# Two-layer graph network: node-stage transfers split at multiples of 16 partitions, spherical rows in groups of 128 and 74, zero fills held back

## The edit

In three places the partitions or the order of transfers change. Transfers of 125 partitions (`xs`, `q0_tab`, `kv0_tab`, `h1_tab`, `q1_tab`, `out`) are issued as two, of 112 and of 13 partitions; the tables `carry0_tab` and `carry1_tab` grow to 128 x 25 rows and are filled and read with 128 partitions. The spherical rows are handled as a group of 128 and a group of 74 partitions, and all but whole multiples of 16 of it go in a transfer of their own. In the start stage 6 of the 32 zero fills of `q0_edge` are issued once `near` is in and the others once the rows of the edge lists are in (before: 4 at once, the others at the head of the next block); the layer norm of `x` moves ahead of the wait for `near`; `q0_tab` is stored ahead of `kv0_tab` and has a semaphore of its own; the first group of tile counts is 2 columns instead of 5.

```diff
+def even(a, b):
+    cut = a + (b - a) // 16 * 16
+    return [(lo, hi) for lo, hi in ((a, cut), (cut, b)) if lo < hi]
...
-            n_groups = [(a, min(a + 5, NJ + 1)) for a in range(0, NJ + 1, 5)]
+            n_groups = [(0, 2)] + [(a, min(a + 5, NJ + 1)) for a in range(2, NJ + 1, 5)]
...
-                    sp.dma_start(xs[:, :, :], x.rearrange("(p j) d -> p j d", j=NJ)).then_inc(x_in, 16)
-                    sp.wait_ge(pad_set, 1)
-                    for k in range(4):
-                        sp.dma_start(*fills[k]).then_inc(filled[k], 16)
+                    for a, b in even(0, NP):
+                        sp.dma_start(xs[a:b, :, :], x.rearrange("(p j) d -> p j d", j=NJ)[a:b]).then_inc(x_in, 16)
+                    sp.wait_ge(near_in, 32)
+                    for k in range(6):
+                        need(sp, filled[k % 4], 16 * (k // 4))
+                        sp.dma_start(*fills[k]).then_inc(filled[k % 4], 16)
...
                     step = Chain(dve, down_steps)
+                    dve.wait_ge(x_in, 32)
+                    layer_norm(dve, step, xs[:, :, :], cen[:, :, :], sq[:, :, :], st, var1, std1, 1)
                     dve.wait_ge(near_in, 32)
...
-                    for k in range(4, len(fills)):
+                    sp.wait_ge(rows_in, 64)
+                    for k in range(6, len(fills)):
...
-                    act.dma_start(kv0_tab.rearrange("(p j) d -> p j d", j=NJ), kvq[:, :, 0:2 * D]).then_inc(tabs, 16)
-                    act.dma_start(q0_tab[0:N, :].rearrange("(p j) d -> p j d", j=NJ), kvq[:, :, 2 * D:3 * D]).then_inc(tabs, 16)
+                    for a, b in even(0, NP):
+                        act.dma_start(q0_tab[0:N, :].rearrange("(p j) d -> p j d", j=NJ)[a:b], kvq[a:b, :, 2 * D:3 * D])\
+                           .then_inc(q0_put, 16)
+                    for a, b in even(0, NP):
+                        act.dma_start(kv0_tab.rearrange("(p j) d -> p j d", j=NJ)[a:b], kvq[a:b, :, 0:2 * D])\
+                           .then_inc(tabs, 16)
...
-                    pool.wait_ge(tabs, 64)
+                    pool.wait_ge(q0_put, 48)
...
-            SG = NST // 2
-            sh_rows = [sb(f"sh_rows{g}", [SG, ST, S], F32, ph) for g in range(2)]
+            sh_groups = [(0, P), (P, NST)]
+            LEFT = NST - P
+            sh_rows = [sb(f"sh_rows{g}", [P, ST, S], F32, ph) for g in range(2)]
...
-                        sp.dma_start(sh_rows[0][:, :, :], a[0:SG * ST, :].rearrange("(p e) s -> p e s", p=SG))\
+                        sp.dma_start(sh_rows[0][:, :, :], a[0:P * ST, :].rearrange("(p e) s -> p e s", p=P))\
                           .then_inc(sh_rows_in, 16)
-                        sp.dma_start(sh_rows[1][0:NST - 1 - SG, :, :],
-                                     a[SG * ST:last_full, :].rearrange("(p e) s -> p e s", e=ST)).then_inc(sh_rows_in, 16)
+                        for lo, hi in even(P, NST - 1):
+                            sp.dma_start(sh_rows[1][lo - P:hi - P, :, :],
+                                         a[lo * ST:hi * ST, :].rearrange("(p e) s -> p e s", e=ST)).then_inc(sh_rows_in, 16)
...
-                    for g in range(2):
+                    for g, (first, end) in enumerate(sh_groups):
                         sp.wait_ge(sh_parts_set, g + 1)
-                        sp.dma_start(sh_tab[g * SG:(g + 1) * SG], sh_parts[:, 0:4, :]).then_inc(sh_put, 16)
-                        sp.dma_start(sh_last_tab[g * SG:(g + 1) * SG, :], sh_parts[:, 4, :]).then_inc(sh_put, 16)
                         sp.wait_ge(sh_split_set, g + 1)
-                        sp.dma_start(sh_split_tab[g * SG:(g + 1) * SG], sh_split[:, :, :].bitcast(F32)).then_inc(sh_put, 16)
+                        for lo, hi in even(first, end):
+                            rows = slice(lo - first, hi - first)
+                            sp.dma_start(sh_tab[lo:hi], sh_parts[rows, 0:4, :]).then_inc(sh_put, 16)
+                            sp.dma_start(sh_last_tab[lo:hi, :], sh_parts[rows, 4, :]).then_inc(sh_put, 16)
+                            sp.dma_start(sh_split_tab[lo:hi], sh_split[rows, :, :].bitcast(F32)).then_inc(sh_put, 16)
                     sp.wait_ge(h1_ready, 1)
-                    sp.dma_start(h1_tab.rearrange("(p j) d -> p j d", j=NJ), cen[:, :, :]).then_inc(tab3, 16)
+                    for a, b in even(0, NP):
+                        sp.dma_start(h1_tab.rearrange("(p j) d -> p j d", j=NJ)[a:b], cen[a:b, :, :]).then_inc(tab3, 16)
...
-                    sp.dma_start(car[:, :, :], carry1_tab[0:N, :].rearrange("(p j) d -> p j d", j=NJ)).then_inc(car_got, 16)
+                    sp.dma_start(car[:, :, :], carry1_tab.rearrange("(p j) d -> p j d", j=NJ)).then_inc(car_got, 16)
                     sp.wait_ge(x_ready, 1)
-                    sp.dma_start(out.rearrange("(p j) d -> p j d", j=NJ), xs[:, :, :]).then_inc(out_sem, 16)
-                    sp.wait_ge(out_sem, 16)
+                    for a, b in even(0, NP):
+                        sp.dma_start(out.rearrange("(p j) d -> p j d", j=NJ)[a:b], xs[a:b, :, :]).then_inc(out_sem, 16)
+                    sp.wait_ge(out_sem, 32)
```

More of the change, by code:

```diff
@@ L137, in gnn @@
         sum0_edge = dram("sum0_edge", (NTR * P, F0))
-        carry0_tab = dram("carry0_tab", (N + 1, F0))
+        carry0_tab = dram("carry0_tab", (P * NJ, F0))
         h1_tab = dram("h1_tab", (N, D))
@@ L153, in gnn @@
         sum1_edge = dram("sum1_edge", (NTR * P, F2))
-        carry1_tab = dram("carry1_tab", (N + 1, F2))
+        carry1_tab = dram("carry1_tab", (P * NJ, F2))
         bank = [ctx.enter_context(nc.psum_tensor(f"bank{k}", [P, 512], F32)) for k in range(8)]
@@ L253, in gnn @@
             tiles_ready, tiles_got, start_ready = sem("tiles_ready"), sem("tiles_got"), sem("start_ready")
+            q0_put = sem("q0_put")
             q_scat, first_set, first_got, first_put = sem("q_scat"), sem("first_set"), sem("first_got"), sem("first_put")
@@ L314, in _ @@
                         act.dma_start(a, b).then_inc(w0_in, 16)
+                    roots(act, st, var1, std1, 1)
                     for a, b in loads:
@@ L521, in _ @@
                 def _(sp):
-                    for k in range(4, len(fills)):
+                    sp.wait_ge(rows_in, 64)
+                    for k in range(6, len(fills)):
                         sp.wait_ge(filled[k % 4], 16 * (k // 4))
                         sp.dma_start(*fills[k]).then_inc(filled[k % 4], 16)
-                    sp.wait_ge(tabs, 64)
+                    sp.wait_ge(tabs, 48)
                     sp.wait_ge(first_got, 16 * 7)
@@ L555, in _ @@
                                              ACT.Copy).then_inc(tpose_out, 1)
-                    act.dma_start(q0_tab[N:N + 1, :], zrow[0:1, 0, :]).then_inc(tabs, 16)
+                    act.dma_start(q0_tab[N:N + 1, :], zrow[0:1, 0, :]).then_inc(q0_put, 16)
                     act.dma_start(q1_tab[N:N + 1, :], zrow[0:1, 0:2, :].rearrange("p a d -> p (a d)")).then_inc(tabs, 16)
-                    roots(act, st, var1, std1, 1)
                     for g, (a, b) in enumerate(hT_groups):
@@ L619, in _ @@
                     dve.tensor_copy(first_i[0:NT - 6 * P, 6:7], dst_r[0:NT - 6 * P, 6, 0:1]).then_inc(first_set, 1)
-                    dve.wait_ge(x_in, 16)
-                    layer_norm(dve, step, xs[:, :, :], cen[:, :, :], sq[:, :, :], st, var1, std1, 1)
                     dve.tensor_scalar(cen[:, :, :], cen[:, :, :], 0.0, None, ALU.max).then_inc(h_ready, 1)
@@ L825, in _ @@
                         b = min(a + 7, NJ)
-                        sp.dma_start(carry0_tab[0:N, :].rearrange("(p j) d -> p j d", j=NJ)[:, a:b, :],
-                                     zq[0:NP, 0:(b - a) * F0].rearrange("p (j d) -> p j d", d=F0)).then_inc(q1_filled, 16)
+                        sp.dma_start(carry0_tab.rearrange("(p j) d -> p j d", j=NJ)[:, a:b, :],
+                                     zq[:, 0:(b - a) * F0].rearrange("p (j d) -> p j d", d=F0)).then_inc(q1_filled, 16)
                     pipelined(sp, [(load_ef, 4), (load_q, 4), (store_w, -1), (fill_q1, 0)], RING)
@@ L1052, in gnn @@
             own = sb("own", [P, NJ, F0], F32, ph)
-            zeros = sb("zeros", [NP, 3 * F2], F32, ph)
-            car = sb("car", [NP, NJ, F0], F32, ph)
+            zeros = sb("zeros", [P, 3 * F2], F32, ph)
+            car = sb("car", [P, NJ, F0], F32, ph)
             zr = sb("zr", [NP, NJ, H0], F32, ph)
@@ L1071, in gnn @@
             tab_q, q1_scat, qf_got, qf_put = sem("tab_q"), sem("q1_scat"), sem("qf_got"), sem("qf_put")
-            SG = NST // 2
-            sh_rows = [sb(f"sh_rows{g}", [SG, ST, S], F32, ph) for g in range(2)]
-            sh_parts = sb("sh_parts", [SG, 5, ST], F32, ph)
-            sh_split = sb("sh_split", [SG, 8, ST], F32R, ph)
+            sh_groups = [(0, P), (P, NST)]
+            LEFT = NST - P
+            sh_rows = [sb(f"sh_rows{g}", [P, ST, S], F32, ph) for g in range(2)]
+            sh_parts = sb("sh_parts", [P, 5, ST], F32, ph)
```

(71 more changed lines are left out.)

## The computation

```python
h = jnp.maximum(_layernorm(x, axis=-1), 0.0)
x = x + _L0_gnn_ref(h, ..., src, dst)              # layer 0
h = jnp.maximum(_layernorm(x, axis=-1), 0.0)
x = x + _L1_gnn_ref(h, edge_attr_64, edge_attr_9, ..., edge_index)   # layer 1

# layer 0: 4 heads of 16
score = exp(clip(sum(k[src] * q[dst]) / 8, -5, 5))
wv = segment_sum(v[src] * score, dst);  z = segment_sum(score, dst)
o = (wv / (z + 1)) @ Wo + bo;  h = feats @ Wf + bf + o;  return h + layernorm(h)

# layer 1: 8 heads of 16, edge_attr_9 is sh (9 spherical values of an edge)
wk, wv = mlp2(edge_attr_64, ...), mlp2(edge_attr_64, ...)
k, v = tensor_product(h[dst], sh, wk, Cqk), tensor_product(h[dst], sh, wv, Cv)
attn = sum(q[src] * k); alpha = segment_softmax(attn, src)   # edge_src, edge_dst = dst, src
out = feats @ W_self + segment_sum(v * alpha) @ W_out;  return batch_norm(out)
```

## Where the time went without the edit

| what | value |
|---|---|
| median of 3 runs | 3721.87 us (3719.45 to 3724.35) |
| the profiled execution, its span | 3721.1 us |
| PE / DVE / ACT / POOL busy | 84% / 74% / 53% / 58% |
| mean granted TensorE clock | 0.913 of full speed |
| node stage, 1335 to 1460 us | PE 0.00, DVE 4.65, ACT 11.83, POOL 0.00 us busy of 125 us |
| node stage, 1460 to 1535 us | PE 34.02, DVE 37.90, ACT 17.36, POOL 1.11 us busy of 75 us |
| node stage, 1535 to 1600 us | PE 4.50, DVE 0.00, ACT 1.96, POOL 29.89 us busy of 65 us |
| start stage, POOL at the gather of `qfirst` | waited 16.4 us for the store of `q0_tab` |

### Its profile

How to read it: one execution, slowest core, us unless ns; L and a number is a source line. 1 busy time by engine, 2 the same in 40 slices (tenths; PEclk the granted TensorE clock), 3 DMA queues, 4 the chain that set the end, 5 groups by cost and what they waited for, 6 DMA issues and landing times. The chain is left out here.

```text
span 3721.1 us, 84042 instructions
## 1 busy us (share of the span) xinstructions
PE 3120.7 (84%) x23119; PEld 2866.8 (77%) x23119; DVE 2745.6 (74%) x4894; ACT 1981.8 (53%) x4757; POOL 2157.0 (58%) x1999
## 2 busy tenths in 40 slices
PE   2099999999999301259999999999999999999963
PEld 1088888888888201149999999999999999999953
DVE  4366666666666201259999999999999999999953
ACT  1033333333333101148888888888888888888830
POOL 2577777777777400256666666666666666666540
PEclk9599999999999655579999999999999999999975
DMA  8399999999999410147777777777777777777730
GB/s 340 85 268 279 279 279 279 280 279 280 279 280 280 115 47 24 63 138 212 213 208 211 211 209 211 212 209 210 213 207 211 212 209 211 212 209 210 213 89 29
DMA packets 806127, 763.30 MB, mean 205 GB/s; under 512 B 398631, under 2 KB 666859, under 8 KB 805183
## 3 DMA queue, kind: packets, MB, share of 16 engines
q1 hardware_dynamic: 629446, 641.21, 56.4%
q0 software_dynamic: 56640, 87.65, 10.0%
q10 hardware_dynamic: 119982, 33.79, 4.1%
HBM read 471.56 MB, written 291.69 MB: 205 GB/s over the span
## 5 line engine op out<-in xcount | busy, mean ns | idle before, releaser
L1382 POOL DMA_INDIRECT xg<-h_tab,src_i x808 | 965.2, 1195 | 222.2 <-issue 188.5
L792 POOL DMA_INDIRECT kv<-kv_tab,src_i x808 | 762.0, 943 | 285.7 <-issue 188.2
L1442 PE MATMUL bank<-C_hi,z_hi 128*128 128x256 f32 x4040 | 657.2, 293 | 0.0
L1442 PE MATMUL bank<-C_lo,z_hi 128*128 128x256 f32 x4040 | 603.9, 279 | 0.0
L1392 POOL TENSOR_TENSOR kq<-kvs,q_of 128x512 f32<-128x512 f32 x202 | 258.7, 1281 | 528.8 <-DVE kvs L1618 528.8
L1442 PEld LDWEIGHTS bank<-C_lo,z_hi 128*128 128x128 f32 x4040 | 530.5, 188 | 0.0
L1442 PEld LDWEIGHTS bank<-C_hi,z_hi 128*128 128x128 f32 x4040 | 529.3, 189 | 0.8
L1597 DVE TENSOR_TENSOR z_lo<-z,z_hi 128x1024 fp32r<-128x1024 f32 x404 | 492.9, 1220 | 25.5 <-ACT z_hi L1494 8.2
L1442 PE MATMUL bank<-C_hi,z_lo 128*128 128x256 f32 x3232 | 509.8, 279 | 0.0
L1494 ACT ACTIVATE z_hi<-z 128x1024 fp32r<-128x1024 f32 x404 | 426.4, 1055 | 138.4 <-PE bank L1442 138.3
L916 DVE TENSOR_TENSOR wsb<-bank,b 128x512 f32<-128x512 f32 x404 | 279.1, 691 | 298.7 <-PE bank L980 298.3
(11 more groups left out here) (258 smaller groups left out, 5176.4 us busy)
## 6 DMA issues: line engine op xcount, KB each, us to landing
w_tab<-wsb SPq DMA_DIRECT2D x202, 512.0 KB, 3.4
sh<-sh_tab SPq DMA_DIRECT2D x404, 256.0 KB
win<-w_tab SPq DMA_DIRECT2D x202, 512.0 KB, 4.7
sum_edge<-rowt SPq DMA_DIRECT2D x202, 288.0 KB, 3.8
q_edge<-zq SPq DMA_DIRECT2D x202, 256.0 KB
qs<-q_edge SPq DMA_DIRECT2D x202, 256.0 KB
sum_edge<-rows ACTq DMA_DIRECT2D x202, 136.0 KB
qs<-q_edge SPq DMA_DIRECT2D x202, 128.0 KB
```

The costliest lines, as they stand in the source:

```text
L792: pool.indirect_dma_start(kv[b][:, q, :], None, kv0_tab, bass.IndirectOffsetOnAxis(ap=src_i[:, i * Q + q:i * Q + q + 1], axis=0))\
L1382: pool.indirect_dma_start(xg[b][:, q, :], None, h1_tab, bass.IndirectOffsetOnAxis(ap=src_i[:, i * Q + q:i * Q + q + 1], axis=0))\
L1442: ins = nc.tensor.matmul(bank[6 + q // 2][:, (q % 2) * 2 * O1:(q % 2 + 1) * 2 * O1], zt[b % 2][:, c, e], ct[:, c, :], start=(n == 0), stop ...
```

## On the chip

Change in run time: -5.7%.

The changed kernel takes 3510.92 us (median of 4 runs, 3508.79 to 3512.59) against 3720.91 us for the kernel before in the same runs: a ratio of 0.9431, 95% interval 0.942 to 0.9442. The profiled execution's span is 3507.0 us.

What follows compares the result with a forecast made beforehand. The prediction took waits for transfers outside the edge loops as the bound, with rates set by partition count. Terms 180 + 24 + 14 = 218 us gave about 3504 us; it predicted 3506 us, range 3480 to 3540.

Steps and rivals of the forecast that it cites:

- The readings of one and sixteen: DMA transfers: 101 rows near 26 GB/s go over one engine, 128 partitions at about 420 GB/s over all sixteen.
- Node stage: Spherical rows and first group's stores land sooner, second conversion starts about 156 us earlier, POOL regains 24.90 us: together 180 us.
- The wait of 24.9 us for the query table: Node stage: the query table no longer queues behind spherical stores, giving back POOL's 24.90 us.
- Start stage: Edge rows about 10 us earlier, layer norm (about 11 us) off the chain, POOL's 16.4 us wait gone; overlapping, about 24 us.
- POOL's wait of 16.4 us for the query table: Start stage: this wait goes, while the fills, 50 us of traffic, still end before the scatter.
- First edge loop: Between start and node stage: the forecast has no term for it; the change acts outside the edge loops.
- Final stage: Carry load falls from 17.09 to about 6.5 us, store behind the last addition loses about 4 of 8 us: 14 us.
- The way in which the kernel would have become slower: Node stage: rate stays 26 GB/s by transfer kind, 128 rows lengthen waits by 21 + 30 us, about 3772 us; slower: 0.02.

## Afterwards

### Why the prediction was right, and where one term was not

The main cause of the 210 us is the number of DMA engines that a transfer gets. The prediction read it from the rates: transfers of 101 partitions at 26 GB/s, of 125 at 105 GB/s, of 128 at 420 GB/s, that is one, five and sixteen engines. The readings of one and sixteen held. For 125 partitions the prediction divided loosely: 105 GB/s is four times 26, not five, as the 17.09 us run from the issue of that load to its landing (in their middle, from 3632 to 3636 us, the rate was 138 GB/s). Five was right all the same: while the output store of 125 partitions ran alone, the DMA engines had a busy share of 0.32 (5/16 is 0.3125) at 130 GB/s. In the changed kernel with whole transfers of 101 partitions put back alone, 3671.8 us were measured instead of 3510.9; with 102 and 100 partitions, also whole, 3521.3; and with 101 partitions cut at 96, 3514.5. In the stores of the first group the DMA engines were busy for a share of 0.06 at 27 GB/s with 101 partitions, of 0.39 at 156 GB/s with 102, and of 0.96 at 368 GB/s with 128.

Node stage, forecast 180 us. Measured 182.7 us. ScalarE's second conversion was forecast near 1299 us; it started at 1281.6 us, after an earlier start of the stage by 17.9 us, so at 1299.5 us on the old clock. Of its wait of 27.0 us only about 14 are transfer: SyncE issued the first group's stores at 1267.3 us, once the carry rows were in place, which the prediction had near 1283 us (1285.2 us on the old clock). The wait of 24.9 us for the query table, which stood in the queue behind the spherical stores, fell to nothing, also with the spherical groups changed alone. That part alone gave 178.5 us.

Start stage, forecast 24 us. This is the term that was mis-sized: it gave 11.9 us. The edge rows were ready 8.2 us earlier (53.11 to 44.91 us, forecast 10). The layer norm left DVE's chain, but DVE then waited 4.9 us for ScalarE's copy of the last rows, so the counting began 13.5 us earlier and its end came 12.0 us earlier (120.4 to 108.5 us). The step that failed is that POOL's wait of 16.4 us for the query table would go while the fills would still end before the scatter into the edge table. The fills did end in time, but the wait stayed, at 18.0 us: from 45 to 98 us all DMA engines are busy at 398 GB/s, and the table's store shares them with the fills. So the scatter, for which DVE's rows were ready at 110.4 us, started at 119.7 us. With 16 fills held back until the table was stored the wait vanished, but the scatter then waited 19.3 us for the fills, and the time was unchanged (3510.2 us). With 12 instead of 6 fills ahead of the edge rows it started at 116.1 us, with the rows 6.7 us late, and the time was 3509.0 us, which the runs do not tell from 3510.9. How early the scatter could start with both chains at their best was not tried.

First edge loop, forecast nothing. It lost 6.0 us, all at its head: from POOL's first instruction in the loop to SyncE's first store of `w_tab` it took 23.6 us before and 17.6 us after. With the spherical groups changed alone the loop kept its length (1071.5 us), and with whole transfers of 101 partitions put back into the changed kernel it stayed short (1066.9 us). At its head the carry table is filled, by 125 partitions before and 128 now, and the nine loads that SyncE issues behind these fills take 10.5 us to issue before and 6.0 us now. That the shape of the fills is the cause is argued from the mechanism above; it was not changed alone.

Final stage, forecast 14 us. Measured 14.2 us, put together differently. The load of the carry rows took 7.7 us from issue to landing (17.09 us before, forecast about 6.5) and left the chain, but the nodes' own rows, gathered one after another by POOL, landed only 4.08 us after the last of them was issued and now end the wait: 8.8 us gained instead of 10.6. The output store gained 3.4 us (8.1 to 4.7 us; forecast 4). The other 2 us lie between the two, and about 1.6 of them are TensorE's clock, which the prediction did not have: the same 100 matmuls ahead of the last norm took 29.2 us before and 27.6 us now. In their first 4.7 us the granted clock was 0.69 of full speed before and 0.94 now, that is, it stood at 2.4 GHz for longer before it fell to 1.2 GHz; ahead of them and of the 25 short matmuls in front, TensorE had been idle for 41.2 us before and for 32.4 us now.

The sum was 218 us and the measured difference 210 us by the medians, 214 us by the profiled executions. That the sum comes so close is in part luck: the start stage's term was 12.1 us too large, and 6.0 us of the first loop and 2.7 us more of the node stage, neither forecast, made up for most of it. The way in which the kernel would have become slower, a rate that stays at 26 GB/s whatever the partition count, is refuted by the 368 GB/s of the new stores, which are the same kind of transfer.

### What to carry to other kernels

Look at the busy share of the DMA engines in a stretch where every compute engine is idle: a share of 1/16 (0.06 here, with 101 partitions) or 5/16 (0.32 here, with 125) instead of 1 says that the shape of the transfer, not its bytes, sets the time. The partition count to avoid first is a prime such as 101; cutting it at the last multiple of 16 and sending the rest in a transfer of its own gave nearly all that a regrouping to 128 gave (3514.5 against 3510.9 us). Where the DMA engines are at full share, as under the zero fills of the start stage, look for the next wait before changing an order: of the two new orders tried there, one swapped a wait of 18.0 us for one of 19.3 us, and the other shortened it but made the edge rows 6.7 us late.

### What was not expected of the hardware

A transfer on one engine also holds up the issue of what stands behind it in its queue. Timelines of SyncE's queue at the head of the node stage, the kernel before, then the changed one (start us, us to issue, line, transfer):

```profile
1245.70 0.25 SPq L1111 DMA_DIRECT2D sh_rows<-in_edge_attr  x1
1245.99 22.79 SPq L1113 DMA_DIRECT2D sh_rows<-in_edge_attr  x1
1268.83 9.50 SPq L1115 DMA_DIRECT2D sh_rows<-in_edge_attr  x1
1278.38 61.72 SPq L1128 DMA_DIRECT2D carry_tab<-zeros  x9
```

```profile
1227.83 0.35 SPq L1126 DMA_DIRECT2D sh_rows<-in_edge_attr  x1
1228.22 1.12 SPq L1129 DMA_DIRECT2D sh_rows<-in_edge_attr  x2
1229.38 0.24 SPq L1131 DMA_DIRECT2D sh_rows<-in_edge_attr  x1
1229.67 10.10 SPq L1144 DMA_DIRECT2D carry_tab<-zeros  x9
```

The load of 101 partitions itself is issued in 0.25 us. Behind it, the load of the second group took 22.79 us to issue (1.12 us now, in two parts), that of the last row 9.50 us (0.24 us now), and the nine fills of the carry table 61.72 us (10.10 us now). The fills have 128 instead of 125 partitions now; in the kernel before with the spherical groups alone changed, where they still have 125, they took 22.39 us. In the changed kernel with 101 partitions cut at 96 the last row and the nine fills took 0.24 and 16.26 us to issue, and with the 101 partitions whole 34.70 and 46.81 us. Fills in flight also slowed the issue of small loads on ScalarE's queue: the last of its weight loads was issued at 36.84 us with 6 fills ahead of the edge rows and at 43.49 us with 12.
